# Target attention on eight cores: the second load of each group moves from SyncE's queue to ScalarE's

**Profiler page.** One profiled execution on the slowest core, in us unless ns is written; L12 is line 12 of the kernel. 1 busy time (PEld: TensorE's weight loads), 2 busy tenths in 40 slices (PEclk: granted clock), 3 DMA queues, 4 the chain that ended last, 5 costly groups with the idle time before them and its releaser, 6 DMA issues.

```text
span 104.9 us, 3276 instructions; the slowest of 8 cores (103.3 to 104.9 us)
## 1 busy us (share of the span) xinstructions
PE 68.4 (65%) x1276; PEld 43.0 (41%) x1276; DVE 76.9 (73%) x85; ACT 39.8 (38%) x136; POOL 29.2 (28%) x90
## 2 busy tenths in 40 slices
PE   0054950295039962966596389979994984995951
PEld 0032320131013651454255133943953864694840
DVE  4814689687958696899789968988895699808310
ACT  0044089930280026203901460354346156227421
POOL 5997800000070006100800250043034025063100
PEclk9999996559975999999999967999999998599999
DMA  1979999999999999999999999999999960000001
GB/s 20 311 197 303 317 318 296 344 316 358 348 321 323 350 349 311 338 321 327 350 316 338 330 345 318 341 323 308 321 333 310 347 244 20 0 3 0 6 0 31
DMA packets 5966, 27.14 MB, mean 259 GB/s; under 512 B 832, under 2 KB 1216, under 8 KB 3904
## 3 DMA queue, kind: packets, MB, share of 16 engines
q1 hardware_dynamic: 5952, 26.95, 78.8%
HBM read 26.81 MB, written 0.13 MB: 257 GB/s over the span
## 4 chain that ended last, share of the span: by engine, by line
DMA 49%; PE 20%; SPq 10%; DVE 9%; issue 7%; ACT 2%; DVEq 0%; ACTq 0%
DMA x<-hist 49%; PE ps_ctx L658 10%; SPq L229 7%; PE ps_scores L630 7%; DVE xT L309 7%; PE ps_y L683 1%; SPq L233 1%; DVE negmax L314 1%; PE ps_trans L671 1%; ACT weights L474 1%; DVE probsT L324 1%; ACT ctxT L515 1%; ACT probs L458 0%; SPq L237 0%; SPq L235 0%
## 5 line engine op out<-in xcount | busy, mean ns | idle before, releaser
L309 DVE STREAM_TRANSPOSE xT<-x 128x2048 f32<-128x2048 f32 (+2 forms) x33 | 60.6, 1844 | 14.6 <-DMA x<-hist 14.6
L630 PE MATMUL ps_scores<-xT,keys 128*32 128x416 f32 (+5 forms) x384 | 30.3, 464 | 19.9 <-DVE xT L309 19.8
L295 POOL COPY weights<-probsT 32x104 f32<-32x104 f32 (+2 forms) x69 | 17.9, 259 | 66.5 <-DVE probsT L324 64.0
L658 PE MATMUL ps_ctx<-x,weights 128*32 128x128 f32 x832 | 26.1, 278 | 4.0 <-DVE xT L309 2.9
L630 PEld LDWEIGHTS ps_scores<-xT,keys 128*32 128x32 f32 x384 | 13.2, 123 | 33.5 <-issue 32.9
L658 PEld LDWEIGHTS ps_ctx<-x,weights 128*32 128x32 f32 x832 | 22.8, 112 | 6.3 <-issue 5.6
L474 ACT COPY weights<-probsT 32x104 f32<-32x104 f32 (+2 forms) x67 | 18.0, 269 | 11.9 <-DVE probsT L324 11.2
L458 ACT ACTIVATE probs<-ps_scores,negmax 128x416 f32<-128x416 f32 (+2 forms) x9 | 5.1, 569 | 34.2 <-DVE negmax L314 34.2
L533 ACT COPY keys<-x 32x128 f32<-32x128 f32 (+1 forms) x20 | 7.3, 368 | 0.3
L314 DVE TENSOR_REDUCE negmax<-ps_scores 128x1 f32<-128x417 f32 (+2 forms) x9 | 4.7, 518 | 3.2 <-PE ps_scores L630 3.2
L324 DVE STREAM_TRANSPOSE probsT<-probs 128x416 f32<-128x416 f32 (+2 forms) x9 | 4.8, 530 | 0.1
(11 more groups left out here) (52 smaller groups left out, 35.1 us busy)
## 6 DMA issues: line engine op xcount, KB each, us to landing
x<-hist SPq DMA_DIRECT2D x16, 1024.0 KB, 14.9
x<-hist SPq DMA_DIRECT2D x8, 768.0 KB, 17.3
x<-hist SPq DMA_DIRECT2D x8, 256.0 KB, 16.1
x<-hist_end SPq DMA_DIRECT2D x8, 128.0 KB, 17.6
x<-consts SPq DMA_DIRECT2D x1, 384.0 KB, 4.7
mask_in<-mask SPq DMA_DIRECT2D x1, 200.0 KB, 8.5
yT<-y_out SPq DMA_DIRECT2D x1, 80.0 KB, 1.6
yT<-y_out SPq DMA_DIRECT2D x1, 48.0 KB, 7.6
```

The lines of the kernel that those rows point to most:

```text
L295: last = nc.gpsimd.tensor_copy(weights[u % 2][QUAD * a:QUAD * (a + 1), t0:t1, tile, a, :], probsT[u % 2][QUAD * tile:QUAD * (tile + 1), t0 ...
L309: nc.vector.transpose(xT[g % 2][:, t0:t1].rearrange("p t s b j -> p (t s b j)"), x[k][:, t0:t1].rearrange("p t s d -> p (t s d)")).then_in ...
L630: last = nc.tensor.matmul(ps_scores[u % 2][QUAD * tile:QUAD * (tile + 1), span], keys[c][:, b, gc * TILES + tile].rearrange("p a h i -> p ...
L658: op = nc.tensor.matmul(ctx_bank(u)[QUAD * tile:QUAD * (tile + 1), :], weights[u % 2][:, t, tile].rearrange("p a m -> p (a m)"), x[g % XBU ...
```

**Old kernel.**

| what | before |
|---|---|
| time, median of 2 runs | 106.12 us (105.6 to 106.64) |
| the profiled execution's own time | 106.79 us |
| its span on the slowest core | 104.9 us (cores: 103.3 to 104.9) |
| VectorE busy | 76.9 us, 73% |
| TensorE matmuls busy | 68.4 us, 65% |
| ScalarE busy | 39.8 us, 38% |
| GpSimd busy | 29.2 us, 28% |
| DMA, mean over the span | 259 GB/s, 27.14 MB |
| chain that ended last, largest shares | DMA 49%, PE 20%, SyncE's queue (SPq) 10%, DVE 9% |

**Reference program.**

```python
q = target_item @ W_q.T                      # (2048, 128), 4 heads of 32
k = history_sequence @ W_k.T                 # (2048, 200, 128)
v = history_sequence @ W_v.T
scores = einsum('bhd,bhld->bhl', q, k) / sqrt(32)
scores = where(mask != 0, scores, -inf)      # mask (2048, 200)
attn = softmax(scores, axis=-1)
y = einsum('bhl,bhld->bhd', attn, v).reshape(2048, 128) @ W_o.T
```

**Modification.** SyncE no longer issues load 1 (steps 4 to 8) of any group. ScalarE issues it on its own DMA queue: for groups 0, 1 and 2 as its first instructions, for group u+3 at the end of its work on group u, behind the same waits for the buffer.

```diff
+BY_ACT = 1
             for i in range(1, len(LOADS)):
-                load(0, i)
+                if i != BY_ACT:
+                    load(0, i)
...
                 for i in range(len(LOADS)):
-                    load(g, i)
+                    if i != BY_ACT:
+                        load(g, i)
...
         @block.scalar
         def _(act):
+            def load(g):
+
+                k, (t0, t1) = g % XBUFS, LOADS[BY_ACT]
+                if g == XBUFS - 1:
+
+                    act.wait_ge(scores_ready, 1)
+                    act.wait_ge(outW_ready, 1)
+                    act.wait_ge(keys_ready, CG + 1)
+                if g >= XBUFS:
+
+                    act.wait_ge(ctx_ready, PARTS[g - XBUFS][-1] + 1)
+                rows = hist[g][t0 * STEP:t1 * STEP].rearrange("(p f) -> p f", p=P)
+                act.dma_start(x[k][:, t0:t1].rearrange("p t s d -> p (t s d)"), rows).then_inc(x_loaded[k][BY_ACT], 16)
...
+            for g in range(XBUFS - 1):
+                load(g)
             for c in range(CHUNKS):
                 copy_targetT(c)
...
                 copy_weights(u)
                 if u >= 1:
                     normalize_ctx(u - 1)
+                if u + XBUFS - 1 < GROUPS:
+                    load(u + XBUFS - 1)
```

**Effect.** Change in run time: +5.1%.

The changed kernel takes 111.42 us (median of 11 runs, 110.87 to 113.27) against 106.02 us for the one before (10 runs): the ratio is 1.0509, 95% interval 1.0468 to 1.0549, so about 5.4 us slower. The profiled execution took 111.42 us; its cores span 104.4 to 109.5 us, where those of before spanned 103.3 to 104.9 us. The slowest core is core 6 in both. Some executions fall into a slower state; the ratios leave them out, and so can differ a little from the quotient of the medians.

The account below looks back on a forecast made before the run. The prediction took the loads to bound the kernel, with VectorE close behind. A loss of 1.6 us at the end against a gain of about 0.4 us in the third slice summed to +1.2 us, 107.3 us, range 104.5 to 110.0.

Parts of the forecast that it names:

- the start: Groups 0 to 2: first buffer release needs the same bytes as before, so VectorE should have caught up; no cost counted.
- the end: Last group: its first load lands up to 3.2 us later, part already spent, so half counted, 1.6 us.
- strongest way to slower: Early ScalarE loads delay constants and group 0 by 3 us, VectorE never recovers, tail adds nearly 3.2 us: 111 us.
- gain of 0.4 us in the first slices: Third slice: a second queue partly fills the dip to 197 GB/s, saving about 0.4 us.
- The middle: Between start and end: the backlog hides ScalarE's later issue of its loads; no cost counted.

**Why the prediction was wrong.**

It forecast 107.3 us, about 1% slower, with a range of 104.5 to 110.0 us; the kernel took 111.42 us, outside it. The picture was right but for the start: a saturated set of DMA engines, a load on an almost empty queue that overtakes SyncE's backlog, and a VectorE that takes the loads in order. It failed in how much of that reaches the end: the start was put at nothing and the end at half its size.

**The main cause.** The change moves no byte less and no byte faster. It puts loads that are not needed yet ahead of bytes that are needed now, once at the start and once at the end. With the second loads of groups 0 to 2 alone on ScalarE's queue the kernel was 2.1% slower, with the last group's second load alone 3.1%; the product of the ratios with groups 0 to 2 and with groups 3 to 7 (1.0214 and 1.0293) is 1.0513, and the whole change measured 1.0509. A second queue was not needed for it: with one queue and the last group's first two loads swapped the kernel was 4.5% slower; there the last group began 2.9 us later on the median core, and the rest of the loss goes with a lower TensorE clock behind it. And a second queue in itself was harmless: with three loads on it, the first two issued only when the constants and the first load of group 0 had landed, the kernel took 105.78 us against 106.22.

**The start was put at nothing, and costs 2.1% (108.44 us against 106.31).** That is with the second loads of groups 0 to 2 alone on ScalarE's queue. This is the step that failed most. The prediction argued that the first release of a buffer needs the same bytes in either order, so that VectorE would have caught up. The bytes were the same, but VectorE stood idle until 17.8 us instead of 9.2 us, and with 7.6 us of transposes, and the softmax work beside them, in a group of 10 us it had gained back only 2.7 of these 8.6 us by the release: the loads of group 4, which wait for it, were issued at 45.0 us instead of 39.1. By then the queues were nearly empty: with the early loads alone the DMA engines' busy share on the slowest core was 0.48 from 44 to 48 us, where before they were busy throughout. The prediction took the backlog as given, and did not ask when it would run out. The mean core lost only 0.5 us by it; the time is that of the slowest core, which lost 2.2 us.

**The strongest way to slower came closest.** This rival, which the prediction set beside its forecast, named the early loads' competition with the constants and group 0 and gave 111 us. That the number fits is partly luck: its two terms, 3 us at the start and 3.2 us at the end, come to 112.3 us on 106.1, and "a little" was taken off without a source. Its mechanism was half right: it said that VectorE never makes up the delay, but VectorE did make up part of it (8.6 us late at the first transpose, 4.65 us at the last group, which holds the cost of the end as well), and what could not be made up on the cores that lost most was transfer time that passed with too little queued, and a smaller share of the rate behind it.

**The end was put at half of a load, 1.6 us, and costs about 3 us.** With the last group's second load alone on ScalarE's queue the time rose from 106.31 to 109.50 us, the worth of a whole load of 1,024 KB at about 330 GB/s (3.2 us). Of that, 2.6 us are the later start of the last group on the median core; with the second loads of groups 3 to 7 on ScalarE's queue it was 2.8 us. The reason for halving was that the transfers end near 86 us, only 4 us after the last group's start; but the delay falls on all that stands in SyncE's queue, the last half of the group before included. That was seen with the last group's first load on ScalarE's queue in place of the second (108.85 us): VectorE waited 2.26 us for the third load of the group before, and not for the load that was moved. There the last group began only about 1 us later, and the greater part of the loss was TensorE at a lower clock.

**The gain of 0.4 us in the first slices did not come.** The prediction hoped that a second queue would fill a dip of the transfer rate near 6 us. On core 6 the rate from the first slice to the third was 20, 311 and 197 GB/s before and 32, 240 and 229 after: the second queue filled part of the dip and dug another. The Trainium skill, "DMA: Bandwidth & Descriptors", section "Issuing engines are not separate DMA queues", says that transfers started by different engines run on the same 16 DMA engines and interleave, so that several issuers save only issue time; the trace agrees, with 202 GB/s in the first 10 us before and 186 after.

**The middle was right.** The prediction said that behind the start the backlog hides ScalarE's later issue. With the second loads of groups 3 to 7 on ScalarE's queue (109.69 us) the kernel was no slower beyond the runs' scatter than with the last group alone (109.50 us). One reading was too round: the DMA engines are not over 90% busy in every slice from the second to the thirty-third, but 0.7 in the third and 0.6 in the thirty-third by the page; the forecast does not rest on it.

What stays open: with the early loads alone the mean core lost 0.5 us and the slowest 2.2 us, so most of the cost of the start is the uneven share of the cores; why a core that is late is served less afterwards was not tested.

**What to carry to other kernels.**

When the transfer engines are saturated, as here, a second queue is not bandwidth but priority: what is put on the shorter queue overtakes, and what stands in the longer one is late by up to its bytes. So ask which bytes the consumer takes next, above all at the start, where nothing is buffered, and at the end, where no work is left to hide a delay. And where loads wait for a buffer to be released, a late start comes back later as an empty queue: compare the time of the release with the time at which the bytes already queued run out.

**What the runs showed of the hardware that was not expected.**

The cores are not served alike once their queues have run low. With the second loads of groups 0 to 2 alone on ScalarE's queue the cores' spans went from 103.3 to 104.9 us to 102.1 to 107.4 us, with the median unchanged; one core moved 409 GB/s in a slice where before it had about 330, while another sat at 259. The Trainium skill, "HBM Reference", section "Specifications (TRN2)", states that two cores share the bandwidth of their memory domain, and that a core which streams alone goes well above its share; that one core's dip feeds its neighbour agrees with these rates. The runs also show which cores go together: 0 and 1, 2 and 3, 4 and 5, 6 and 7. In the profiled executions of the changed kernel and of the one with the early loads alone, in each of these pairs the core that issued the loads of group 4 earlier moved more from 48 to 52 us (405 against 283 GB/s on cores 3 and 2 after the change) and ended earlier (104.4 against 109.2 us). Over ten executions of the changed kernel, the deviations of the cores' spans from their mean correlate at -0.74 within these pairs, and at -0.08 to 0.12 in other pairings (0 with 2, 0 with 3 or 0 with 4, and so on): where one core of a pair is late, the other is early.

A late load can cost more than its delay, by way of TensorE's clock. With one queue and the last group's first two loads swapped, the granted clock on the slowest core was 0.60 and 0.55 from 90 to 98 us, close to the lower of the two levels (1.2 of 2.4 GHz), and a run of 32 weighted-sum matmuls took 1.94 us, where the same 32 matmuls took 1.66 us with the second loads on ScalarE's queue, at 0.73, and 1.08 us on a core of the kernel before at 1.00. The engine had waited 2.53 us and 1.73 us for transposes just before. All eight cores show it: they begin the last group 2.9 us later than before (median), but take 22.6 to 23.9 us from there to the end, where seven cores of before, at 1.00, take 21.2 to 21.3.
